# Seven half-size block products in place of eight in three chunks of a condition network

**Trace summary.** The page is one execution under the profiler, slowest core; times in us unless marked ns, Lnnn a source line. Parts: engine busy times, 40 slices in busy tenths (PEclk is TensorE's granted clock), DMA queues, the critical chain, the costliest instruction groups (busy, mean ns, idle before and its releaser), DMA issues.

```text
span 2437.0 us, 27621 instructions
## 1 busy us (share of the span) xinstructions
PE 2388.0 (98%) x11223; PEld 1985.3 (81%) x11223; DVE 991.7 (41%) x1360; ACT 871.2 (36%) x1235; POOL 377.3 (15%) x332
## 2 busy tenths in 40 slices
PE   8999999999999999999999999999999999999995
PEld 5878888888888888888888888888888888888884
DVE  5764434222333343223343342224433322257767
ACT  4664333222433232223243232223433222236762
POOL 2686000000010000000000000000100000007897
PEclk9999999999999999999999999999999999999997
DMA  6442111211011112110211111112111111152212
GB/s 221 177 182 78 70 47 40 87 52 52 35 70 52 52 52 77 45 52 26 96 38 49 52 54 60 43 52 87 52 52 35 70 52 52 36 189 89 91 70 91
DMA packets 42192, 175.39 MB, mean 72 GB/s; under 512 B 5698, under 2 KB 10306, under 8 KB 27476
## 3 DMA queue, kind: packets, MB, share of 16 engines
q1 hardware_dynamic: 36452, 144.26, 16.7%
q0 software_dynamic: 5616, 29.36, 3.2%
HBM read 145.82 MB, written 27.79 MB: 71 GB/s over the span
## 4 chain that ended last, share of the span: by engine, by line
PE 96%; DVE 1%; issue 1%; POOL 1%; ACT 0%; DMA 0%; POOLq 0%; DVEq 0%; ACTq 0%
PE pair L71 23%; PE pair L73 23%; PE pair L72 23%; PE pair L1234 2%; PE pair L1226 2%; PE pair L1224 2%; PE pair L1232 2%; PE pair L1233 2%; PE pair L1225 2%; PE pair L616 2%; PE pair L614 2%; PE pair L615 2%; PE pair L542 2%; PE pair L1201 1%; PE pair L1185 1%
## 5 line engine op out<-in xcount | busy, mean ns | idle before, releaser
L1599 DVE TENSOR_TENSOR h_lo<-g,h_hi 128x512 fp32r<-128x512 f32 x256 | 179.5, 701 | 744.9 <-ACT h_hi L1429 744.6
L1427 ACT ACTIVATE g<-pair,bias_cols 128x512 f32<-128x512 f32 x256 | 176.5, 690 | 648.2 <-PE pair L73 411.8
L71 PE MATMUL pair<-h_hi,w_hiB 128*128 128x512 f32 x1024 | 399.0, 390 | 0.0
L73 PE MATMUL pair<-h_hi,w_loB 128*128 128x512 f32 x1024 | 398.4, 389 | 0.0
L72 PE MATMUL pair<-h_lo,w_hiB 128*128 128x512 f32 x1024 | 398.4, 389 | 0.0
L71 PE MATMUL pair<-o_hi,w_hiA 128*128 128x512 f32 x768 | 299.1, 390 | 0.0
L73 PE MATMUL pair<-o_hi,w_loA 128*128 128x512 f32 x768 | 298.8, 389 | 0.0
L72 PE MATMUL pair<-o_lo,w_hiA 128*128 128x512 f32 x768 | 298.8, 389 | 0.0
L1382 ACT ACTIVATE w_hiB<-w_raw 128x2048 fp32r<-128x2048 f32 x36 | 69.1, 1919 | 529.3 <-PE pair L73 504.8
L1822 POOL COPY acc<-xr 128x1024 f32<-128x1024 f32 x16 | 15.9, 1035 | 1349.7 <-PE pair L1262 1349.7
L73 PEld LDWEIGHTS pair<-h_hi,w_loB 128*128 128x128 f32 x1024 | 192.2, 188 | 40.1
(11 more groups left out here) (291 smaller groups left out, 4177.6 us busy)
## 6 DMA issues: line engine op xcount, KB each, us to landing
w_raw<-in_units_a SPq DMA_DIRECT2D x32, 1024.0 KB, 5.0
w_raw<-in_units_b SPq DMA_DIRECT2D x32, 1024.0 KB, 4.8
w_raw<-in_units_c SPq DMA_DIRECT2D x16, 1024.0 KB, 4.8
x<-stage SPq DMA_DIRECT2D x32, 256.0 KB, 2.1
x_tok<-x SPq DMA_DIRECT2D x12, 512.0 KB, 7.4
last_wd_raw<-in_w_packed SPq DMA_DIRECT2D x12, 512.0 KB, 3.7
x<-first_x SPq DMA_DIRECT2D x5, 1024.0 KB, 3.8
w_raw<-fold_m SPq DMA_DIRECT2D x4, 1024.0 KB, 6.8
```

The costliest lines, as they stand in the source:

```text
L71: pe.matmul(out, lh, rh, start=(i == 0), stop=False)
L73: last = pe.matmul(out, ll, rh, start=False, stop=(i == len(terms) - 1))
L1427: act.activation(g[q % 2][:], bank[q % 4], ACT.Gelu, bias=bias_at).then_inc(gelu_done, 1)
L1599: v.tensor_tensor(h_lo[:, j, cols(n)], g[q % 2][:], h_hi[:, j, cols(n)].bitcast(F32), ALU.subtract).then_inc(hlo_done, 1)
```

**Starting point.**

| what | before |
|---|---|
| median of 3 runs (lowest to highest) | 2440.1 us (2440.07 to 2441.8) |
| profiled execution: its own time; span in the trace | 2438.82 us; 2437.0 us |
| TensorE matmul busy | 2388.0 us (98%), 11223 matmuls |
| VectorE, ScalarE, GpSimd busy | 991.7 us (41%), 871.2 us (36%), 377.3 us (15%) |
| granted TensorE clock, mean | 0.995 |
| chain that ended last, TensorE's share | 96% |
| memory traffic | 175.39 MB, mean 72 GB/s |

**Computes.**

```python
q = x @ Wq; k = x @ Wk; v = x @ Wv
attn = softmax(einsum('btd,bTd->btT', q, k) * scale)
attn_out = einsum('btT,bTd->btd', attn, v) @ Wp + bp
cms_out = gelu(attn_out @ cW1 + cb1) @ cW2 + cb2        # condition network, 512 -> 2048 -> 512
cms_out = cms_out + target_embed
concat = concatenate([attn_out, cms_out], axis=-1)
modifier = gelu(concat @ mW1 + mb1) @ mW2 + mb2         # modifier network, 1024 -> 2048 -> 512
out = clip(x + cms_out + modifier, 0.0, 1.0)
```

**Patch.** In chunks 1, 2 and 3 of the condition network, the hidden product (512x512 weights by 512x1024 activations) is cut into 2x2 blocks and computed with seven block products in place of eight. GpSimd forms the sums of the four activation blocks (once for each token block) and of the weight blocks (for each chunk); ScalarE and VectorE split them. A hidden tile is then a sum of up to four results: ScalarE copies the first three of a half chunk to SBUF and VectorE merges the seven. The output product of these chunks takes the sum's tiles in order, with other PSUM banks. The space for the copies is that of `acc`, which is stored to memory at the start of a token block and loaded back at the end of chunk 3. Slot C's first matrix is loaded in chunk 3. The core of the diff:

```diff
+    SEVEN = range(1, CH)
+    FACTORS = ((0, 0), (6, 2), (2, (1, 1)), (4, 4), (1, (0, 0)), (5, 1), (3, 3))
+    M_BANK = ((0, 1, 2, 3, 4, 5, 6), (7, 0, 1, 2, 3, 4, 5))
+    CORNER = ((3, 3, 0, 0), (5, 1, 1, 0), (7, 2, 0, 1), (8, 0, 1, 1))
+    O_BANK = ((4, 5, 6, 7), (6, 7, 4, 5))
...
-                load_bc(s, 1, min(s, 1), units_b[0])
+                load_bc(s, 1, 0, units_b[0])
                 if s:
                     store(s - 1)
+                sp.wait_ge(acc_init, KD * s + KD)
+                sp.dma_start(spill, acc[:].rearrange("p k n -> p (k n)")).then_inc(spilled, 16)
                 for c in range(CH):
                     load_a(s, 2 + c, units_a[1 + c])
-                    if s == 0 and c == 0:
-                        load_bc(s, 2, 0, units_c[0])
-                    load_bc(s, 2 + c, 1, units_b[1 + c])
+                    if c == CH - 1:
+                        load_bc(s, 2 + c, 0, units_c[0])
+                        sp.wait_ge(merged, merged_before(s, CH))
+                        sp.wait_ge(gelu_done, HTILES * s + TILES * CH)
+                        sp.wait_ge(spilled, 16 * (2 * s + 1))
+                        sp.dma_start(acc[:].rearrange("p k n -> p (k n)"), spill).then_inc(spilled, 16)
+                    load_bc(s, 2 + c, c // (CH - 1), units_b[1 + c])
...
+            def condition_seven(s, c):
+                pe.wait_ge(lo_done["A"], NA * s + c + 2)
+                if c == 1:
+                    pe.wait_ge(clo_done, (5 + TILES) * s + 5)
+                low = [a_lo[:, i] for i in range(5)] + [corner_lo[:, i] for i in range(2)]
+                for u in range(2):
+                    for i, (w, x) in enumerate(FACTORS):
+                        if (u, i) == (0, 4):
+                            pe.wait_ge(acc_done, HTILES * s + TILES * c - 1)
+                        if (u, i) == (0, 5):
+                            pe.wait_ge(acc_done, HTILES * s + TILES * c)
+                        if u and i in (1, 3):
+                            pe.wait_ge(merged, merged_before(s, c) + 4 + i)
+                        terms = []
+                        for k in range(2):
+                            ms = slice(u * P, (u + 1) * P)
+                            if isinstance(x, tuple):
+                                right = (o_hi[:, 2 * x[0] + k, cols(x[1])], o_lo[:, 2 * x[0] + k, cols(x[1])])
+                            else:
+                                right = (sum_hi[x][:, k, :], sum_lo[x][:, k, :])
+                            terms.append(((a_hi[:, w, k, ms], low[w][:, k, ms]), right))
+                        product(pe, bank[M_BANK[u][i]], terms).then_inc(hid_mm, 1)
+            def out_seven(s, c):
+                pe.wait_ge(lo_done["B"], NBU * s + c + 2)
+                tile_at = HTILES * s + TILES * c
+                pe.wait_ge(hlo_done, tile_at + TILES - NH)
+                for r in range(KD):
+                    pe.wait_ge(merged, merged_before(s, c) + (8, 9, 15, 16)[r])
+                    product(pe, bank[O_BANK[1][r]], unit_terms("B", r, h_hi, h_lo, 0)).then_inc(out_mm, 1)
+                pe.wait_ge(hlo_done, tile_at + TILES)
+                for r in range(KD, TILES):
+                    pe.wait_ge(acc_done, tile_at + r - 3)
+                    product(pe, bank[O_BANK[1][r % 4]], unit_terms("B", r % KD, h_hi, h_lo, 1)).then_inc(out_mm, 1)
...
+            def sums_high(s):
+                act.wait_ge(summed, sums_before(s, 1))
+                for i in range(5):
+                    act.activation(sum_hi[i][:], sum_raw[i][:], ACT.Copy).then_inc(chi_done, 1)
+            def corners_high(s, c):
+                raw = w_raw[0].rearrange("p (k n) -> p k n", k=KD)
+                act.wait_ge(raw_in[0], 16 * (NA * s + c + 2))
+                act.activation(a_hi[:, 5], raw[:, 0:2, 0:BN], ACT.Copy)
+                act.activation(a_hi[:, 6], raw[:, 2:4, BN:2 * BN], ACT.Copy).then_inc(hi_done["A"], 1)
+            def mixed_high(s, c):
+                act.wait_ge(summed, sums_before(s, c + 1))
+                act.activation(a_hi[:, 0:5], a_raw[:], ACT.Copy).then_inc(hi_done["A"], 1)
+            def keep(s, c, u):
+                if c == 1 and u == 0:
+                    act.wait_ge(spilled, 16 * (2 * s + 1))
+                for i in range(3):
+                    act.wait_ge(hid_mm, products_before(s, c) + 7 * u + i + 1)
+                    act.activation(kept[u][i][:], bank[M_BANK[u][i]], ACT.Copy).then_inc(chi_done, 1)
+            def chunk_seven(s, c):
+                for q in range(TILES):
+                    u = q // 4
+                    if q % 4 == 0:
+                        keep(s, c, u)
+                    ready, m, i, n = CORNER[q % 4]
+                    j = 2 * i + u
+                    at = HTILES * s + TILES * c + q + 1
+                    act.wait_ge(merged, merged_before(s, c) + 8 * u + ready)
+                    act.wait_ge(hlo_done, at - 2)
+                    act.activation(g[q % 2][:], kept[u][m][:], ACT.Gelu, bias=cb1[:, c * KD + j:c * KD + j + 1]).then_inc(gelu_done, 1)
+                    act.wait_ge(gelu_done, at)
+                    act.activation(h_hi[:, j, cols(n)], g[q % 2][:], ACT.Copy).then_inc(hhi_done, 1)
...
+                        chunk_seven(s, c)
+                    else:
+                        chunk(s, c)
+                    if c + 1 in SEVEN:
+                        corners_high(s, c + 1)
+                        if c == 0:
+                            sums_high(s)
+                        mixed_high(s, c + 1)
+                    else:
+                        split("A", NA * s + c + 3)
+                        split("C", nb + 6)
                     act.wait_ge(out_mm, HTILES * s + TILES * c + TILES)
-                    split("B", nb + c + 4)
+                    split("B", nb + c + (3 if c < CH - 1 else 4))
...
+            def corners_low(s, c):
+                raw = w_raw[0].rearrange("p (k n) -> p k n", k=KD)
+                v.wait_ge(hi_done["A"], a_highs(s, c + 2) - 1)
+                v.tensor_tensor(corner_lo[:, 0], raw[:, 0:2, 0:BN], a_hi[:, 5].bitcast(F32), ALU.subtract)
+                v.tensor_tensor(corner_lo[:, 1], raw[:, 2:4, BN:2 * BN], a_hi[:, 6].bitcast(F32), ALU.subtract)
+            def mixed_low(s, c):
+                v.wait_ge(hi_done["A"], a_highs(s, c + 2))
+                v.tensor_tensor(a_lo[:], a_raw[:], a_hi[:, 0:5].bitcast(F32), ALU.subtract).then_inc(lo_done["A"], 1)
+            def sums_low(s, i):
+                v.wait_ge(chi_done, HIGHS * s + i + 1)
+                v.tensor_tensor(sum_lo[i][:], sum_raw[i][:], sum_hi[i][:].bitcast(F32), ALU.subtract)                 .then_inc(clo_done, 1)
+            def merge(s, c):
+                for u in range(2):
+                    m = [bank[b] for b in M_BANK[u]]
+                    k0, k1, k2, k3 = (t[:] for t in kept[u])
+                    before, own = products_before(s, c) + 7 * u, merged_before(s, c) + 8 * u
+                    copied = HIGHS * s + 5 + 6 * (c - 1) + 3 * u
+                    v.wait_ge(chi_done, copied + 2)
+                    v.tensor_tensor(k3, m[1], k0, ALU.add).then_inc(merged, 1)
+                    v.wait_ge(chi_done, copied + 3)
+                    v.wait_ge(merged, own + 1)
+                    v.tensor_tensor(k3, k3, m[2], ALU.subtract).then_inc(merged, 1)
+                    v.wait_ge(hid_mm, before + 4)
+                    v.wait_ge(merged, own + 2)
+                    v.tensor_tensor(k3, m[3], k3, ALU.add).then_inc(merged, 1)
+                    if u:
+                        for q in (2, 3):
+                            hidden_low(s, c, q)
+                    v.wait_ge(hid_mm, before + 5)
+                    v.tensor_tensor(k0, k0, m[4], ALU.subtract).then_inc(merged, 1)
+                    v.tensor_tensor(k1, m[4], k1, ALU.add).then_inc(merged, 1)
+                    hidden_low(s, c, 4 * u)
+                    v.wait_ge(hid_mm, before + 6)
+                    v.wait_ge(merged, own + 4)
+                    v.tensor_tensor(k0, m[5], k0, ALU.add).then_inc(merged, 1)
+                    v.tensor_tensor(k2, m[5], k2, ALU.add).then_inc(merged, 1)
+                    hidden_low(s, c, 4 * u + 1)
+                    v.wait_ge(hid_mm, before + 7)
+                    v.wait_ge(merged, own + 6)
+                    v.tensor_tensor(k0, m[6], k0, ALU.add).then_inc(merged, 1)
+                for q in (6, 7):
+                    hidden_low(s, c, q)
+            def hidden_low(s, c, q):
+                ready, m, i, n = CORNER[q % 4]
+                j = 2 * i + q // 4
+                v.wait_ge(hhi_done, HTILES * s + TILES * c + q + 1)
+                v.tensor_tensor(h_lo[:, j, cols(n)], g[q % 2][:], h_hi[:, j, cols(n)].bitcast(F32),
+                                ALU.subtract).then_inc(hlo_done, 1)
...
+                        merge(s, c)
+                    else:
+                        hidden_lo(s, c)
                     if c == 0:
```

(148 more changed lines are left out.)

**Estimate beforehand.** The prediction took TensorE to bound the kernel where the change acts, starting a matmul every 226 ns without a pause. It summed 2440 - 33 + 41 + 15 + 17 = 2480 us, range 2458 to 2502.

**After the run.** The edit cost 2.2% of the run time.

The changed kernel takes 2493.62 us (median, 2492.0 to 2495.43) against 2440.14 us: a ratio of 1.0218, 95% interval 1.02 to 1.0235, or 53.5 us more. The span of the profiled execution went from 2437.0 to 2491.1 us, 54.1 us more.

The account below looks back on a forecast made before the run.

Parts of the forecast that it names:

- The saving: First product of each of twelve chunks falls from 96 matmuls to 84: 144 x 0.226 = 32.6 us off TensorE, all on the path.
- The wait inside the chunk: TensorE waits after a chunk's first product for the sixth remainder, at 22.5 us against 19.0: 3.45 us, 12 x 3.45 = 41.
- The wait after chunk 0: Between chunks 0 and 1, VectorE forms the mixed weights' remainder only after the last accumulation: 3.85 us, 4 x 3.85 = 15.
- The wait ahead of the modifier network: Before the modifier network, VectorE's late split and delayed remainders of the sum hold TensorE: 4 x 4.35 = 17 us.
- the split behind the last accumulation: Before the modifier network, the split of its second matrix now follows the last accumulation: about 3.25 us each of four times.
- the remainders of the sum: Before the modifier network, the next matrix shares a buffer; its load and splits delay these remainders about 1.1 us more.
- GpSimd's sums should be hidden: GpSimd's sums for the seven-product chunks were expected to be hidden, with no term in the forecast's sum.
- the spill of the accumulator to memory: Storing the accumulator to memory was expected to be hidden, with no term in the forecast's sum.

**Why the prediction came close, and which of its steps missed.**

The prediction said 2480 us, 2458 to 2502, and slower; 2493.6 us was measured. The direction and the main cause were as forecast. Two terms of its sum were too large, and two costs were missing from it.

**The main cause.** TensorE saves 32.6 us of matmuls and then stands still for 57.7 us in 24 new waits, for sums and remainders that VectorE makes, and loses another 20.9 us at half clock behind 13 of them. With the merges, GpSimd's activation sums and two orders of VectorE taken out of the way together, and all matmuls kept, the kernel took 2417.6 us, 24 us less than before the change.

**The saving, 32.6 us: right.** The trace lost 144 matmuls, and the run with these waits out of the way kept 24 us of what they are worth.

**The wait inside the chunk: mechanism right, size too large.** The prediction laid sixteen merges of 0.69 us and the gelu pairs end to end, set the end of the sixth remainder, on which TensorE waits, at 22.5 us after the chunk's first matmul, and got 3.45 us of wait a chunk, 41 us. Measured were 23.9 us in twelve waits, about 2.0 each, and 2 us in which the array drains. The step that failed is the price of an operation laid end to end: VectorE's back-to-back operations start 0.60 us apart although each shows 0.69 (815.05, 815.65, 816.25 in the trace). Eight such distances in a row lead to the sixth remainder, which takes 0.7 us off. In the four chunks in which GpSimd does nothing beside it, that remainder ends 20.9 us after the first matmul, 1.6 us sooner than laid out; where the other 0.9 us lies stays open. With the merges cut to 8 of 512 columns the twelve waits fell to 3.7 us and the time to 2462.5 us.

**The wait after chunk 0: right.** Foretold 15 us, measured 14.1. With the remainder of the mixed weights moved ahead of the last two accumulations it fell to 2.2 us and the time to 2478.7 us; with GpSimd's activation sums nearly gone, and VectorE's order kept, it stayed at 14.1. So the order made it.

**The wait ahead of the modifier network: right in its first part.** 13 us of the foretold 17 were the split behind the last accumulation; 12.3 were measured, and moving the split alone brought 2477.8 us. The other 4.4 us, the remainders of the sum, did not appear: TensorE came to them 0.7 to 1.0 us late, after about 1.5 us lost at half clock. With idle matmuls filled into the waits they did appear, 4.3 us in four.

**"GpSimd's sums should be hidden": wrong.** GpSimd's own time is hidden, its effect on VectorE is not. In chunk 0 the remainders took 2.60 to 2.88 us each while GpSimd added activation blocks, 0.69 before, and TensorE waited 7.4 us in four places. With these sums cut to 8 columns seven of eight remainders took 0.69 to 0.99 us, that wait was gone, and the kernel took 2484.4 us. The sums of the weight blocks cost something too: in eight of the twelve seven-product chunks they start ahead of the sixth remainder, which then took 0.98 us, once 1.28, and 0.68 in the four chunks without them. That is 2.7 of the 23.9 us of waits; these sums were in all the runs, so the trace alone shows it.

**Missing altogether: the clock.** The prediction counted a wait at its length. Behind the new waits the granted clock fell to 0.50 (1.2 GHz), in 13 stretches of about 1.6 us, 20.9 us (23.9 us in all in the trace, none before). With idle matmuls in the waits, two stretches were left and the kernel took 2478.6 us, although it did more work. The prediction's 41 and 17 us were about 19 us too much, and the clock and the remainders in chunk 0 about 28 too little: the errors cancel in part, so the closeness of the total owes something to luck.

That the spill of the accumulator to memory costs nothing was not tried by itself; the run without the four waits leaves at most about 1 us unexplained.

**What to carry to other kernels.**

On an engine that is busy 98% of the time, fewer matmuls help only if what must happen between them fits into what is left: here each chunk gained 12 x 0.227 = 2.7 us and paid about 2.2 for a longer chain to the next product, before any other loss. Count a new pause of the bottleneck engine at its length and at what the clock does behind it, and look in the trace for which instruction's place in an engine's program, not its duration, ends the wait: two of the four waits here all but went away by moving lines. Work given to an idle engine must also be priced by the instructions of its neighbour that it slows.

**What the runs showed of the hardware.**

- VectorE and GpSimd slow each other, but not in every operation. The timelines of the kernel after show GpSimd's sums of activation blocks, VectorE's remainders beside them, and then an accumulation that takes one input from PSUM:

```profile
751.80 11.26 POOL L2031 TENSOR_TENSOR quarter<-o_hi,o_lo 128x1024 f32<-128x1024 f32 x4
763.14 13.90 POOL L2040 TENSOR_TENSOR sum_raw<-quarter,quarter 128x1024 f32<-128x1024 f32 x5
777.01 9.80 POOL L2049 TENSOR_TENSOR a_raw<-w_raw 128x512 f32<-128x512 f32 x5
```

```profile
752.59 16.60 DVE L1782 TENSOR_TENSOR h_lo<-g,h_hi 128x512 fp32r<-128x512 f32 x6 [0.22 <-ACT h_hi L1551]
...
780.54 0.69 DVE L1789 TENSOR_TENSOR x_tok<-pair,x_tok 128x512 f32<-128x512 f32 x1 [0.61 <-PE pair L73]
```

  Six remainders, both inputs in SBUF, take 16.60 us, 2.77 each, about as long as one GpSimd sum (11.26 / 4 = 2.82); the accumulation at 780.54 keeps its 0.69 us while GpSimd is busy. GpSimd is slowed too: its sums of two weight blocks took 1.26 us at the shortest, and 2.27 at 784.54, beside VectorE's remainders of the activation sums. The Trainium skill (SBUF — State Buffer, section "Who interferes with whom") says that a VectorE instruction with two SBUF inputs contends with a GpSimd instruction that reads SBUF, and that one with at most one SBUF input, outside certain modes, does not. The trace agrees with both.
- Behind 13 of the 24 new pauses of one execution, each of about 2 to 3.5 us, the granted clock fell to 0.50; behind the other 11, of about 2 us, it did not. The time of such a kernel scatters more (2471 to 2483 us with the split of the modifier's second matrix moved) than that of the kernel before (2439.7 to 2442.7).
